# A graph attention layer: v of groups 2 to 14 as seven block products

## The chip, the cores and the metric

The kernel runs on one core of one Trainium2 chip. The metric is the device time of one execution in microseconds, as the median of several runs. A core has TensorE (PE, with its weight loads shown as PEld), VectorE (DVE), ScalarE (ACT), GpSimd (POOL) and SyncE (SP, which here only issues transfers). Each works through its own instructions in order, and they wait for one another on semaphores.

## The reference

x is 128 graphs of 64 nodes with 512 features, adj their adjacency (integers), and there are three weights of 512 x 512:

```python
output = einsum('bni,io->bno', x, weight)
q = einsum('bni,io->bno', x, wq)
k = einsum('bni,io->bno', x, wk)
alpha = einsum('bno,bmo->bnm', q, k)
alpha = maximum(alpha, 0) * (adj != 0)
alpha = softmax(alpha, axis=1)
out = layernorm(x + einsum('bnm,bmo->bno', alpha, output))
```

## The kernel before

M = wq wk^T is made once, so that the logits of a graph are x M x^T; z is M's side applied to x, and v is x W. The 128 graphs go in G = 16 groups of eight: a group is 512 rows, in R = 4 tiles of 128 (two graphs each). Float32 precision comes from split operands: each matrix is a HIGH part (a cast to the reduced type) and a LOW part (the difference), and every product is made of three: high x high, high x low, low x high (split_product). So each split costs a cast, on ScalarE, and a subtraction, on VectorE or GpSimd.

z of groups 1 to 15 comes from seven products of half-sized blocks instead of eight (Winograd's form of Strassen's scheme). M's sums of blocks are made once. x's four sums t_raw are made for each group by GpSimd (add_t), cast by ScalarE and given low parts by GpSimd (t_part), into t_split. Partial results go from PSUM to parts (keep on ScalarE), are added on (add_up on VectorE), and the four blocks of z are then split: z21 and z12 with their low parts on VectorE, two others (added_part) on GpSimd. v is made plainly: v_tile is 4 chunks x 3 products of 512 columns for each of the four tiles; v_part casts each tile on ScalarE and subtracts on VectorE.

Step g of an engine's program treats several groups at once, in an order written out by hand. TensorE's step g is: z products 1, 2, 6, 5, 7 of group g; attend of tiles 0 and 1 of group g - 1 (the probabilities, as block matrices "blocks", times v); z product 4; attend of tiles 2 and 3; z product 3; v of tile 0; the logits; v of tiles 1, 2 and 3. The attends write the two PSUM banks attended[0] and [1] in turn, so tile 2's waits until tile 0's residual was added. Steps 0, 1, 2 (third=True) and 15 (last) have orders of their own; the others are written as a loop.

VectorE's step g begins with rest(g - 1): fold the logits' two halves and mask them, subtract the maximum, v_part 1, softmax, the low parts of blocks, v_part 2, the two transposes of x's halves of the next group (turn_half), v_part 3, and the mask of the next group (make_mask: the comparison "linked" and a transpose). Then come add_up of z and the residuals, statistics, z21 and z12. ScalarE casts what VectorE and GpSimd need, takes the exponential, and normalises the finished rows in four pieces once GpSimd has made scale and shift. GpSimd's step is turn_low for both halves (the low part of the turned x, after ScalarE's cast of it), then added_part, add_t, t_part and the scales. The whole adjacency (8 transfers) is loaded near the start, and w_raw and wq_raw share SBUF with the rows of x (x_sb). SP's queue issues x in two forms, turned (x_quads, for the next but one group) and in rows (x_sb), and the stores.

## Time and profile before

| | |
|---|---|
| median of 3 runs | 477.71 us (477.53 to 478.22) |
| profiled execution, its own time | 477.36 us |
| its span, first to last instruction | 475.6 us |
| TensorE busy | 462.7 us, 97% of the span |
| VectorE, GpSimd, ScalarE busy | 355.7, 303.5, 242.0 us |
| mean granted clock of TensorE | 0.995 of full speed |

Times in the rows are from the start of the span. A matmul's duration in the trace is that of one going through the array; back to back they overlap, so the pace is read from start to next start. "out<-in" names what an instruction writes and reads; xcount is how many instructions a row merges; the brackets say how long the engine was idle before it and for what.

### The profile page before, as it was taken

What the parts mean: (1) busy time and instruction counts of PE and PEld (TensorE: products, weight loads), DVE (VectorE), ACT (ScalarE), POOL (GpSimd) and SP (SyncE); (2) the same over time, 40 slices, a digit from 0 to 9 for tenths busy, and PEclk for the clock granted to TensorE, in tenths of its full rate; (3) what the DMA queues carried; (4) which work ended last, traced back from release to release, by engine and by line L of the source; (5) the groups of instructions that cost most, each with busy time, mean ns of one, the idle gap of its engine ahead of it and who ended that gap; (6) DMA issues with size and microseconds to landing.
All of it is one profiled execution on the core that took longest, in us unless ns stands there. A gap on an engine that the chain in (4) does not pass through costs nothing.

```text
span 475.6 us, 8012 instructions
## 1 busy us (share of the span) xinstructions
PE 462.7 (97%) x2875; PEld 415.7 (87%) x2875; DVE 355.7 (75%) x597; ACT 242.0 (51%) x400; POOL 303.5 (64%) x266
## 2 busy tenths in 40 slices
PE   7999899999999999999999999999999999999994
PEld 5888899988899898989989898999989898998974
DVE  4676898849778867778887767687778768777656
ACT  4454435655563645455474455547455555645242
POOL 1105788966949395784939588593948759393213
PEclk9999999999999999999999999999999999999998
DMA  8999040726236071624408062541707153402122
GB/s 201 250 169 263 2 90 0 178 88 173 95 72 195 8 192 67 176 88 97 167 25 239 0 181 83 110 154 41 224 0 192 73 137 128 176 1 106 71 88 90
DMA packets 70883, 55.84 MB, mean 117 GB/s; under 512 B 18640, under 2 KB 53456, under 8 KB 70864
## 3 DMA queue, kind: packets, MB, share of 16 engines
q1 hardware_dynamic: 70416, 55.19, 42.2%
q10 hardware_dynamic: 448, 0.39, 0.3%
q8 instruction: 12, 0.20, 0.2%
q14 instruction: 7, 0.06, 0.0%
HBM read 38.80 MB, written 16.78 MB: 117 GB/s over the span
## 4 chain that ended last, share of the span: by engine, by line
PE 85%; DVE 4%; POOL 3%; ACT 3%; SPq 2%; issue 2%; DMA 1%; POOLq 0%; DVEq 0%; ACTq 0%
PE product L307 62%; PE raw_logits L347 8%; PE attended L381 8%; PE raw_logits L349 3%; DMA x_sb<-in_L_gnn_wq 1%; ACT x_sb L569 1%; PE raw_logits L307 1%; PE attended L307 1%; POOL xT L1050 1%; SPq L200 1%; POOL t_raw L1091 1%; SPq L204 1%; POOL t_split L1095 1%; DVE probs L869 1%; DVE linked L836 0%
## 5 line engine op out<-in xcount | busy, mean ns | idle before, releaser
L307 PE MATMUL product<-w_split,xT 128*128 128x512 f32 (+1 forms) x780 | 182.5, 389 | 1.0 <-DVE xT L724 1.0
L307 PEld LDWEIGHTS product<-w_split,xT 128*128 128x128 f32 x780 | 142.8, 188 | 30.0 <-DVE xT L724 1.4
L1050 POOL TENSOR_TENSOR xT<-halfT,xT 128x1024 fp32r<-128x1024 f32 x30 | 73.2, 2462 | 120.6 <-ACT xT L504 120.6
L307 PE MATMUL product<-t_split,m_split 128*128 128x256 f32 x720 | 91.7, 283 | 0.9 <-ACT parts L540 0.8
L307 PEld LDWEIGHTS product<-t_split,m_split 128*128 128x128 f32 x720 | 89.3, 191 | 3.1 <-ACT parts L540 1.7
L1095 POOL TENSOR_TENSOR t_split<-t_raw,t_split 128x512 fp32r<-128x512 f32 x60 | 85.2, 1441 | 1.9 <-ACT t_split L557 1.9
L307 PEld LDWEIGHTS product<-xT,m_split 128*128 128x128 f32 x588 | 77.6, 191 | 4.7 <-issue 0.6
L307 PE MATMUL product<-xT,m_split 128*128 128x256 f32 (+1 forms) x588 | 80.6, 292 | 0.2 <-DVE v L746 0.2
L569 ACT ACTIVATE x_sb<-x_sb,shift,rstd 128x512 f32<-128x512 f32 x63 | 46.6, 807 | 48.2 <-POOL shift L1068 48.1
L807 DVE TENSOR_TENSOR x_sb<-attended,x_sb 128x512 f32<-128x512 f32 x60 | 39.0, 683 | 37.5 <-PE attended L381 37.5
L347 PE MATMUL raw_logits<-xT,zT 128*128 128x256 f32 x256 | 60.0, 331 | 0.0
L746 DVE TENSOR_TENSOR v<-product,v 128x512 fp32r<-128x512 f32 x63 | 42.9, 681 | 21.5 <-ACT v L562 21.2
L349 PE MATMUL raw_logits<-xT,zT 128*128 128x128 f32 x256 | 56.9, 222 | 0.0
L545 ACT CAST zT<-parts 128x512 fp32r<-128x512 f32 x45 | 28.0, 622 | 54.4 <-DVE parts L780 54.3
L349 PEld LDWEIGHTS raw_logits<-xT,zT 128*128 128x128 f32 x256 | 49.0, 191 | 0.6
L557 ACT CAST t_split<-t_raw 128x512 fp32r<-128x512 f32 x60 | 35.8, 621 | 26.9 <-POOL t_raw L1091 26.8
L347 PEld LDWEIGHTS raw_logits<-xT,zT 128*128 128x128 f32 x256 | 48.2, 188 | 0.6
L1074 POOL TENSOR_TENSOR zT<-parts,zT 128x512 fp32r<-128x512 f32 x30 | 39.0, 1301 | 15.0 <-ACT zT L545 15.0
L381 PE MATMUL attended<-v,blocks 128*128 128x512 f32 x180 | 46.6, 394 | 1.3 <-DVE blocks L877 1.3
L540 ACT COPY parts<-product 128x512 f32<-128x512 f32 x45 | 26.4, 587 | 33.9 <-PE product L307 33.9
L562 ACT CAST v<-product 128x512 fp32r<-128x512 f32 x63 | 36.3, 581 | 11.8 <-PE product L307 11.4
L812 DVE BATCH_NORM_STATS2 stats<-x_sb 128x6 f32<-128x512 f32 x63 | 41.6, 682 | 0.0
(84 smaller groups left out, 513.6 us busy)
## 6 DMA issues: line engine op xcount, KB each, us to landing
x_sb<-in_x SPq DMA_DIRECT2D x16, 1024.0 KB, 5.2
x_quads<-in_x SPq DMA_DIRECT2D x60, 256.0 KB, 4.4
out<-x_sb SPq DMA_DIRECT2D x15, 1024.0 KB, 7.2
adj_sb<-in_adj SPq DMA_DIRECT2D x8, 256.0 KB, 4.4
t_raw<-in_L_gnn_wk SPq DMA_DIRECT2D x16, 64.0 KB, 3.7
x_sb<-in_L_gnn_wq SPq DMA_DIRECT2D x2, 512.0 KB, 5.1
out<-x_sb SPq DMA_DIRECT2D x4, 256.0 KB, 2.2
x_sb<-in_L_gnn_weight SPq DMA_DIRECT2D x6, 128.0 KB, 4.0
```

Of the source, the lines that this page charges most:

```text
L307: mm = nc.tensor.matmul(bank, stationary(c, s), moving(c, t), start=(starts and c == 0 and s == t), stop=(c == last and s == LOW), skip_gr ...
L347: nc.tensor.matmul(raw_logits[:, r], zT[:, c, HIGH, rows], xT[:, slot, c, :, rows], start=(c == 0), stop=False)
L349: mm = nc.tensor.matmul(raw_logits[:, r, HIGH], zT[:, c, LOW, rows], xT[:, slot, c, HIGH, rows], start=False, stop=(c == C - 1))
L381: mm = nc.tensor.matmul(attended[r % 2][:], blocks[:, s, r, :], v[:, r, t, :], start=(s == t), stop=(s == LOW))
L562: nc.scalar.copy(v[:, r, HIGH, :], product[bank][:]).then_inc(v_high, 1)
L569: nc.scalar.activation(x_sb[:, slot, r, :], x_sb[:, slot, r, :], ACT.Identity, bias=shift[:, r:r + 1], scale=rstd[:, r:r + 1]).then_inc(no ...
L746: return nc.vector.tensor_tensor(split[:, LOW, :], whole, split[:, HIGH, :].bitcast(F32), ALU.subtract)
L807: nc.vector.tensor_tensor(x_sb[:, slot, r, :], attended[r % 2][:], x_sb[:, slot, r, :], ALU.add).then_inc(residual_added, 1)
L812: nc.vector.bn_stats(stats[:, r, :], x_sb[:, slot, r, :]).then_inc(stats_ready, 1)
L1050: nc.gpsimd.tensor_tensor(xT[:, slot, h * H:(h + 1) * H, LOW, :], halfT[:, h], xT[:, slot, h * H:(h + 1) * H, HIGH, :].bitcast(F32), ALU.s ...
L1074: nc.gpsimd.tensor_tensor(z_block(LOW, J, n), two_rows(parts[:, 3 + i]), z_block(HIGH, J, n).bitcast(F32), ALU.subtract).then_inc(z_low_po ...
L1095: nc.gpsimd.tensor_tensor(t_split[:, i, :, LOW, :], t_raw[:, i], t_split[:, i, :, HIGH, :].bitcast(F32), ALU.subtract).then_inc(t_low, 1)
```

## The change

v of groups 2 to 14 is made by seven block products too. Their left factors are x's own blocks and the sums in t_split that z already uses; their right factors are W's blocks and four sums of them, made and split once near the start (add_w, w_sum_part). W is stored by blocks now. A group's v is 7 products x 2 row halves x 2 chunks x 3 = 84 matmuls of 256 columns, in place of 4 x 4 x 3 = 48 of 512. Logits of tiles 0 and 1 stand after v product 6, those of tiles 2 and 3 after v product 7, and v products 2, 3 and 4 behind them. Groups 0, 1 and 15 keep the plain v.

The copies, adds and splits of v's parts go as z's: keep_v and v_added_part on ScalarE, add_up_v, v21_part and v12_part on VectorE, v_added_part on GpSimd. Much is moved: ScalarE's exponential and block casts go to the start of the next step; its normalising goes between keeps of v; the turned halves are transposed at the end of VectorE's step; GpSimd makes the scales ahead of the t_parts. The adjacency comes group by group into two slots (load_adj, eight transfers each).

```diff
-        w_split = sb("w_split", [P, C, 2, D], F32R)
+        w_split = sb("w_split", [P, 8, H, 2, W], F32R)
...
-        adj_sb = sb("adj_sb", [P, G * R, N], I32)
+        adj_sb = sb("adj_sb", [P, 2 * R, N], I32)
...
+        FANCY = 2
+        V_ORDER = (1, 5, 6, 7, 2, 3, 4)
+        W11, W12, W21, W22 = range(4)
+        V_LEFT_SUM = {7: 0, 6: 1, 5: 2, 3: 3}
+        W_SUMS = (7, 5, 6, 4)
+        V_RIGHT = {1: W11, 2: W21, 3: W22, 4: 4, 5: 5, 6: 6, 7: 7}
+        def v_bank(k):
+            return attended[0] if k == 2 else attended[1] if k in (5, 3) else product[3]
+        def v_place(k, g):
+            return 7 * (g - FANCY) + V_ORDER.index(k) + 1
...
+            def load_adj(g):
+                slot = g % 2
+                if g > 1:
+                    sp.wait_ge(compared, g - 1)
+                for t in range(TB):
+                    for h in range(N // Q):
+                        for k in range(N // Q):
+                            sp.dma_start(adj_sb[(t * 2 + h) * Q:(t * 2 + h + 1) * Q, slot * R:(slot + 1) * R, k * Q:(k + 1) * Q],
+                                         adj_blocks[t, h, k, :, g * R:(g + 1) * R]).then_inc(adj_loaded[slot], 16)
...
-            for g in range(G - 1):
-                if g + 3 < G - 1:
-                    load_turned(g + 3)
-                store(g)
+            load_adj(2)
+            for g in range(1, G):
                 if g + 2 < G:
-                    load_rows(g + 2)
+                    load_adj(g + 2)
+                if g + 2 < G - 1:
+                    load_turned(g + 2)
+                store(g - 1)
+                if g + 1 < G:
+                    load_rows(g + 1)
...
+            def v_product(g, slot, k):
+                for i in range(H):
+                    def left(c, s):
+                        if k in V_LEFT_SUM:
+                            return t_split[:, V_LEFT_SUM[k], c, s, i * P:(i + 1) * P]
+                        r = H + i if k == 4 else i
+                        return xT[:, slot, c if k == 1 else H + c, s, r * P:(r + 1) * P]
+                    mm = split_product(v_bank(k)[:, i * W:(i + 1) * W], left, lambda c, s: w_split[:, V_RIGHT[k], c, s, :],
+                                       chunks=range(H), starts=k in (1, 2, 5) and i == 0, last=H - 1, goes_on=True)
+                mm.then_inc(v_done, 1)
...
+            def attend(g, r, plain):
+                if r == 0 and plain:
                     pe.wait_ge(v_low, R * g + R)
+                elif r == 0:
+                    pe.wait_ge(v_block_low, 2 * (g - FANCY) + 2)
+                    pe.wait_ge(v_block_low_pool, 2 * (g - FANCY) + 2)
...
+                if not second:
+                    v_product(g, slot, 1)
+                    pe.wait_ge(residual_added, R * g)
+                    v_product(g, slot, 5)
+                    pe.wait_ge(v_kept, 3 * (g - FANCY) + 1)
+                    v_product(g, slot, 6)
+                    logits_of(g, slot, tiles=(0, 1))
+                    pe.wait_ge(v_kept, 3 * (g - FANCY) + 2)
+                    v_product(g, slot, 7)
+                    logits_of(g, slot, tiles=(2, 3))
+                    v_product(g, slot, 2)
+                    pe.wait_ge(v_added, 3 * (g - FANCY) + 1)
+                    v_product(g, slot, 3)
+                    pe.wait_ge(v_kept, 3 * (g - FANCY) + 3)
+                    v_product(g, slot, 4)
+                    return
...
+            def w_sum_part(n):
+                act.wait_ge(w_added, n + 1)
+                k = W_SUMS[n]
+                nc.scalar.copy(w_split[:, k, :, HIGH, :], w_sum_raw(k)).then_inc(w_sums_high, 1)
...
+            def keep_v(g, i, k):
+                act.wait_ge(v_done, v_place(k, g))
+                nc.scalar.copy(parts[:, i], product[3][:]).then_inc(v_kept, 1)
+            def v_added_part(g, i, place, n, j):
+                act.wait_ge(v_added, 3 * (g - FANCY) + i + 1)
+                nc.scalar.copy(v_block(HIGH, n, j), two_rows(parts[:, place])).then_inc(v_block_high, 1)
+            def v21_part(g):
+                act.wait_ge(v_done, v_place(4, g))
+                nc.scalar.copy(v_block(HIGH, 1, 0), two_rows(product[3][:])).then_inc(v_block_high, 1)
             def normalise_tile(slot, r):
                 nc.scalar.activation(x_sb[:, slot, r, :], x_sb[:, slot, r, :], ACT.Identity, bias=shift[:, r:r + 1],
@@ -582,11 +693,14 @@
             tile_part(3, 2)
             w_part(2)
             w_part(3)
+            for n in range(3):
+                w_sum_part(n)
...
+                    act.wait_ge(probs_ready, g + 1)
+                    for t in range(TB):
+                        nc.scalar.copy(blocks[t * N:(t + 1) * N, HIGH, :, t * N:(t + 1) * N],
+                                       probs[t * N:(t + 1) * N]).then_inc(blocks_high, 1)
                 if first:
                     m_sums_part(0)
@@ -623,7 +747,11 @@
...
                         added_part(g, 0, 0, 0)
@@ -649,23 +777,39 @@
                         for r in (2, 3):
                             normalise_tile(slot, r)
                         added_part(g, 2, 0, 1)
-                        t_parts(T_ORDER)
                     else:
                         keep(g, 0, 1)
+                        v_added_part(g - 1, 2, 5, 0, 1)
+                        blocks_part(g - 1)
                         if not last:
                             turn_part(0)
+                        keep(g, 1, 6)
+                        if not last:
                             turn_part(1)
-                        keep(g, 1, 6)
                         added_part(g, 0, 0, 0)
                         keep(g, 2, 7)
                         added_part(g, 1, 1, 1)
                         z21_part(g)
-                        if not last:
-                            t_parts(T_ORDER[0:2])
                         added_part(g, 2, 0, 1)
-                        if not last:
-                            t_parts(T_ORDER[2:4])
+                    if not second and not last:
+                        keep_v(g, 0, 1)
+                        keep_v(g, 1, 6)
+                        t_part(g + 1, 1)
+                        act.wait_ge(shift_ready, g)
+                        for r in (0, 1):
+                            normalise_tile(1 - slot, r)
+                        keep_v(g, 2, 7)
+                        t_part(g + 1, 0)
+                        t_part(g + 1, 2)
+                        act.wait_ge(out_ready, R * g)
+                        v_added_part(g, 0, 4, 1, 1)
+                        for r in (2, 3):
+                            normalise_tile(1 - slot, r)
+                        act.wait_ge(v_done, v_place(3, g))
+                        t_part(g + 1, 3)
+                        v_added_part(g, 1, 3, 0, 0)
+                        return
...
-                act.wait_ge(shifted, g + 1)
-                nc.scalar.activation(logits[:], logits[:], ACT.Exp).then_inc(exp_ready, 1)
+                exp(g)
...
-                elif not first and not second:
-                    v_part(g, 2)
-                    v_part(g, 3)
...
+            def add_up_v(g, place, k, kept):
+                dve.wait_ge(v_done, v_place(k, g))
+                dve.wait_ge(v_kept, 3 * (g - FANCY) + kept + 1)
+                nc.vector.tensor_tensor(parts[:, place], v_bank(k)[:], parts[:, kept], ALU.add).then_inc(v_added, 1)
+            def v21_part(g):
+                dve.wait_ge(v_block_high, C * (g - FANCY) + 3)
+                nc.vector.tensor_tensor(v_block(LOW, 1, 0), two_rows(product[3][:]), v_block(HIGH, 1, 0).bitcast(F32),
+                                        ALU.subtract).then_inc(v_block_low, 1)
+            def v12_part(g):
+                dve.wait_ge(v_block_high, C * (g - FANCY) + 4)
+                nc.vector.tensor_tensor(v_block(LOW, 0, 1), two_rows(parts[:, 5]), v_block(HIGH, 0, 1).bitcast(F32),
+                                        ALU.subtract).then_inc(v_block_low, 1)
...
+            def add_w():
+                dve.wait_ge(w_low, H)
+                dve.wait_ge(w_low_pool, C - H)
+                nc.vector.tensor_tensor(w_sum_raw(7), w_raw_block(1, 1), w_raw_block(0, 1), ALU.add).then_inc(w_added, 1)
+                nc.vector.tensor_tensor(w_sum_raw(5), w_raw_block(0, 0), w_raw_block(0, 1), ALU.subtract).then_inc(w_added, 1)
+                dve.wait_ge(w_added, 2)
+                nc.vector.tensor_tensor(w_sum_raw(6), w_sum_raw(7), w_raw_block(0, 0), ALU.subtract).then_inc(w_added, 1)
+                dve.wait_ge(w_added, 3)
+                nc.vector.tensor_tensor(w_sum_raw(4), w_raw_block(1, 0), w_sum_raw(6), ALU.subtract).then_inc(w_added, 1)
+            def w_sum_part(n):
+                dve.wait_ge(w_sums_high, n + 1)
+                k = W_SUMS[n]
+                nc.vector.tensor_tensor(w_split[:, k, :, LOW, :], w_sum_raw(k), w_split[:, k, :, HIGH, :].bitcast(F32),
...
+            add_w()
...
-            def rest(g, last):
-                fold_and_mask(g)
-                subtract_max(g)
-                v_part(g, 1)
-                softmax(g, False)
-                blocks_part(g)
-                v_part(g, 2)
-                if not last:
-                    turn_half(g + 1, 0)
-                    turn_half(g + 1, 1)
-                v_part(g, 3)
-                make_mask(g + 1)
+            def rest_of_second():
+                fold_and_mask(1)
+                subtract_max(1)
+                v_part(1, 1)
+                softmax(1, False)
+                blocks_part(1)
+                v_part(1, 2)
+                turn_half(2, 0)
+                turn_half(2, 1)
+                v_part(1, 3)
+                make_mask(2, 1, 0)
+                add_up(2, 0, 2, 0)
+            def rest(g, half, slot):
+                fold_and_mask(g - 1)
+                add_up_v(g - 1, 3, 2, 0)
+                subtract_max(g - 1)
+                add_up_v(g - 1, 5, 3, 1)
+                softmax(g - 1, False)
+                v21_part(g - 1)
+                blocks_part(g - 1)
+                dve.wait_ge(v_block_low_pool, 2 * (g - FANCY))
+                add_up(g, 0, 2, 0)
+                v12_part(g - 1)
+                make_mask(g, half, slot)
...
+            def step(g, half, slot, third=False, turns=True, last=False):
+                if third:
+                    rest_of_second()
+                else:
+                    rest(g, half, slot)
                 dve.wait_ge(x_loaded[1 - slot], 16 * (half + slot))
-                for r in (0, 1):
-                    add_residual(g - 1, 1 - slot, r)
+                add_residual(g - 1, 1 - slot, 0)
+                add_up(g, 1, 5, 2)
+                add_residual(g - 1, 1 - slot, 1)
                 take_stats(g - 1, 1 - slot, 0)
-                add_up(g, 1, 5, 2)
-                take_stats(g - 1, 1 - slot, 1)
+                z21_part(g)
                 for r in (2, 3):
                     add_residual(g - 1, 1 - slot, r)
-                z21_part(g)
                 add_up(g, 2, 3, 1)
-                for r in (2, 3):
+                for r in range(1, R):
                     take_stats(g - 1, 1 - slot, r)
                 dve.wait_ge(stats_ready, R * g)
                 z12_part(g)
                 aggregate(range(R))
-                if not last:
-                    v_part(g, 0)
+                if last:
+                    return
+                if turns:
+                    turn_half(g + 1, 0)
+                    turn_half(g + 1, 1)
+                dve.wait_ge(z_low_pool, 2 * (g - 1) + 2)
+                add_up_v(g, 4, 5, 2)
...
+            def v_added_part(g, i, place, n, j):
+                pool.wait_ge(v_block_high, C * (g - FANCY) + i + 1)
+                nc.gpsimd.tensor_tensor(v_block(LOW, n, j), two_rows(parts[:, place]), v_block(HIGH, n, j).bitcast(F32),
+                                        ALU.subtract).then_inc(v_block_low_pool, 1)
...
-                    for i in T_ORDER[0:2]:
-                        t_part(g + 1, i)
                 scales()
                 if not last:
-                    for i in T_ORDER[2:4]:
+                    for i in T_ORDER[0:3]:
                         t_part(g + 1, i)
+                    v_added_part(g, 0, 4, 1, 1)
+                    t_part(g + 1, T_ORDER[3])
+                    v_added_part(g, 1, 3, 0, 0)
```

## Rows read from the trace of the kernel before

**Rows 1.** The page: the chain that ended last, by engine and by line

```profile
PE 85%; DVE 4%; POOL 3%; ACT 3%; SPq 2%; issue 2%; DMA 1%; POOLq 0%; DVEq 0%; ACTq 0%
PE product L307 62%; PE raw_logits L347 8%; PE attended L381 8%; PE raw_logits L349 3%; DMA x_sb<-in_L_gnn_wq 1%; ACT x_sb L569 1%; PE raw_logits L307 1%; PE attended L307 1%; POOL xT L1050 1%; SPq L200 1%; POOL t_raw L1091 1%; SPq L204 1%;
```

**Rows 2.** Busy time by stretch, the fourth step and a steady one

```profile
core 0: us, PE busy (x) PEld busy (x) DVE busy (x) ACT busy (x) POOL busy (x), PEclk, DMA share, GB/s
105.23:134.45 29.22, 28.30 (x176) 25.12 (x177) 23.23 (x40) 15.59 (x27) 19.82 (x16) 1.00 0.37 109
216.97:244.47 27.50, 27.50 (x177) 25.03 (x176) 22.65 (x36) 14.60 (x24) 19.61 (x16) 1.00 0.42 114
```

**Rows 3.** Timeline of TensorE: start, length, instruction

```profile
205.05 0.28 PE L347 MATMUL raw_logits<-xT,zT 128*128 128x256 f32 x1
...
208.70 8.44 PE L307 MATMUL product<-w_split,xT 128*128 128x512 f32 x36
216.97 3.04 PE L307 MATMUL product<-xT,m_split 128*128 128x256 f32 x24
219.84 4.48 PE L307 MATMUL product<-t_split,m_split 128*128 128x256 f32 x36
224.16 1.55 PE L381 MATMUL attended<-v,blocks 128*128 128x512 f32 x6
225.55 1.59 PE L307 MATMUL product<-t_split,m_split 128*128 128x256 f32 x12
```

**Rows 4.** Groups by line, whole span: busy, mean ns, idle before

```profile
L540 ACT COPY parts<-product 128x512 f32<-128x512 f32 x45 | 26.4, 587 | 33.9 <-PE product L307 33.9
...
L780 DVE TENSOR_TENSOR parts<-product,parts 128x512 f32<-128x512 f32 x45 | 30.3, 674 | 1.5 <-PE product L307 0.9
```

**Rows 5.** Timeline of VectorE and ScalarE from fold to blocks

```profile
208.90 1.41 DVE L846 TENSOR_REDUCE logits<-raw_logits 64x256 f32<-64x512 f32 x2 [1.62 <-PE raw_logits L349]
...
212.18 0.95 DVE L858 TENSOR_TENSOR logits<-logits,neg_max 128x256 f32<-128x256 f32 x1
...
214.98 0.42 DVE L869 TENSOR_TENSOR probs<-logits,inverse 128x256 f32<-128x256 f32 x1
215.44 0.83 ACT L686 CAST blocks<-probs 64x256 fp32r<-64x256 f32 x2 [1.51 <-DVE probs L869]
215.87 0.87 DVE L877 TENSOR_TENSOR blocks<-probs,blocks 64x256 fp32r<-64x256 f32 x2 [0.47 <-ACT blocks L686]
```

**Rows 6.** z12's line (ns, min/median/max), and one z12 in the timeline

```profile
L790 DVE TENSOR_TENSOR zT<-parts,zT x15: 691/1403/1825, 65.4 to 451.9; 128x512 fp32r<-128x512 f32 x15
...
204.08 1.33 POOL L1091 TENSOR_TENSOR t_raw<-halfT,t_raw 128x512 f32<-128x512 f32 x1
204.51 1.45 DVE L790 TENSOR_TENSOR zT<-parts,zT 128x512 fp32r<-128x512 f32 x1
```

**Rows 7.** Timeline: turned halves and the comparison, in two steps

```profile
219.22 2.00 ACT L504 CAST xT<-halfT 128x1024 fp32r<-128x1024 f32 x2
220.35 4.83 POOL L1050 TENSOR_TENSOR xT<-halfT,xT 128x1024 fp32r<-128x1024 f32 x2 [7.50 <-ACT xT L504]
220.38 2.53 DVE L836 TENSOR_SCALAR linked<-adj_sb 128x256 f32 x1
...
247.79 0.27 DVE L836 TENSOR_SCALAR linked<-adj_sb 128x256 f32 x1
247.85 4.85 POOL L1050 TENSOR_TENSOR xT<-halfT,xT 128x1024 fp32r<-128x1024 f32 x2 [7.58 <-ACT xT L504]
```

**Rows 8.** Timeline: GpSimd's scales, ScalarE's normalising, end of add_t

```profile
208.31 0.21 POOL L1056 TENSOR_TENSOR var_eps<-moments,eps 128x4 f32<-128x4 f32 x1
...
210.20 2.94 ACT L569 ACTIVATE x_sb<-x_sb,shift,rstd 128x512 f32<-128x512 f32 x4 [3.65 <-POOL shift L1068]
...
232.77 3.00 POOL L1095 TENSOR_TENSOR t_split<-t_raw,t_split 128x512 fp32r<-128x512 f32 x2
```

**Rows 9.** Timeline of the start: W's low parts, wq's first cast

```profile
11.24 2.56 POOL L1045 TENSOR_TENSOR w_split<-x_sb,w_split 128x512 fp32r<-128x512 f32 x2 [8.87 <-ACT w_split L520]
...
16.14 0.59 ACT L512 CAST zT<-raw_logits 128x512 fp32r<-128x512 f32 x1 [4.53 <-PE raw_logits L389]
```

More of the change, by code:

```diff
@@ L446, in step @@
                 pe.wait_ge(turned_low, halves_before(g) + 2)
-                pe.wait_ge(v_low, R if second else R * g - R + 2)
+                plain = second or third
+                if plain:
+                    pe.wait_ge(v_low, R if second else R * g - R + 2)
                 z_product(g, slot, 1)
@@ L625, in step @@
                     act.wait_ge(logits_ready, g)
-                    act.wait_ge(v_ready, R * g)
+                    if second or third:
+                        act.wait_ge(v_ready, R * g)
+                    else:
+                        v21_part(g - 1)
+                        exp(g - 1)
                     if second:
@@ L683, in step @@
                     act.wait_ge(blocks_cleared, 1)
-                act.wait_ge(probs_ready, g + 1)
-                for t in range(TB):
-                    nc.scalar.copy(blocks[t * N:(t + 1) * N, HIGH, :, t * N:(t + 1) * N],
-                                   probs[t * N:(t + 1) * N]).then_inc(blocks_high, 1)
+                blocks_part(g)
                 if first:
@@ L904, in _ @@
             tile_part(0, 3)
-            for j in range(C):
+            for j in range(C - 1):
                 m_part(j)
+            w_sum_part(0)
+            w_sum_part(1)
+            m_part(C - 1)
             def turn_half(g, h, first=False):
```

113 lines of the change are left out of this document (67 added, 46 removed).

## The prediction

> **What bounds the kernel now.** I read the chain that ended last first: TensorE's own work is 85% of it, and one line, the split products, 62% [rows 1]. Then the busy time by stretch. A steady step takes 27.50 us from one z product 1 to the next, and TensorE is busy in all of it, at granted clock 1.00, the upper level of 2.4 GHz; VectorE has 22.65, GpSimd 19.61 and ScalarE 14.60 [rows 2]. Eleven of the fifteen steps with a group ahead of them are like that (134.45 to 436.97 us is 302.5, or 11 x 27.50); the fourth takes 29.22 because TensorE stands still in it [rows 2]. So instructions removed from TensorE are worth their pace, as long as the three others keep up; that second half is what has to be worked out.
>
> The timeline gives TensorE's pace as start to next start. 36 products of 512 columns from 208.70 to 216.97 are 229.7 ns each; 24 of 256 columns from 216.97 to 219.84 are 119.6 ns; six of an attend take 1.39 us; the logits 208.70 - 205.05 = 3.65 us [rows 3]. The sum is 48 x 0.2297 + 84 x 0.12 + 2 x 1.39 + 3.65 = 27.5 us, the whole step.
>
> **The change on TensorE.** v loses 48 products of 512 columns (11.03 us) and gains 7 x 2 x 2 x 3 = 84 of 256 columns. They have z's shape and operands of z's kind, so z's own pace is the price: 84 x 0.1196 = 10.05 us, or 10.08 at the pace of 36 of them from 219.84 to 224.16 [rows 3]. That is 0.95 us less per group; 0.92 with the sum's roundings. 13 groups: 12.0 us, and a step of 26.6 us. The weight loads rise by 36 a group, but z's stretches already have one load for each 256 columns at that same pace. The Trainium skill (TensorE: Matmul & The Clock Gate, Back-to-back issue gap) prices an isolated warm matmul at columns / 2.4 + 2.5 ns, 215.8 and 109.2 ns; by it the saving would be an estimated 1.19 us a group, 15.4 in all. The rows here are slower, 229.7 and 119.6, and they decide.
>
> **The other engines by count.** ScalarE: four copies of v out, three keeps (0.587) and four block casts (of the same size) in: +1.8 us. VectorE: four subtractions out, three adds (0.674) and two subtractions in: +0.7. GpSimd: two more of a shape that took 1.33, +2.7 [rows 4, 6]. Against 14.6, 22.65 and 19.6 in a step of 26.6 none is full. What can go wrong is order.
>
> **Where it gets tight.** Offsets below are from the start of z product 1. By the paces the attends of the group before want to start at 7.20, the second pair at 10.03, z product 7 at 5.76. Before, the logits of a group ended 15.46 us ahead of its attend (208.70 to 224.16, [rows 3]). Now only v products 2, 3 and 4 lie behind them: 4.32 + 7.20 = 11.52 us. The chain from the fold at 208.90 to the blocks' low parts at 216.74 took 7.84 [rows 5]. New in it are an add of v ahead of the maximum (0.6, but the exponential waits for v product 4's cast on ScalarE anyway), v21's subtraction (0.6, half of it under ScalarE's cast), the add of z and v12's subtraction (0.6 + 0.69). So v12 would be done 0.2 + 7.84 + 0.2 + 0.6 + 0.7 = 9.5 us after the logits; 2.0 us to spare.
>
> But these VectorE operations don't always take their short time. Where GpSimd has an operation in flight, one whose two inputs both lie in SBUF waits for its end: the subtraction of the maximum took 0.95 us beside 0.42 for the product of the same shape that makes the probabilities [rows 5]; z12 took 0.69 at its shortest and 1.45 with a GpSimd operation begun 0.43 us ahead of it [rows 6]; and so does the adjacency comparison, which has one input: 2.53 us when GpSimd's 2.4 us subtraction began 0.03 us ahead, 0.27 us when it came 0.06 us behind [rows 7]. The Trainium skill (SBUF — State Buffer, SBUF: two separate sides) calls this an exclusive lock for the whole instruction between GpSimd and a VectorE operation with two SBUF inputs or in a two-port mode; by that, the trace agrees.
>
> The change puts v12, which reads parts and v, both SBUF, where GpSimd's first turned-half subtraction becomes ready. Both hang on the probabilities. GpSimd: ScalarE's two block casts (0.83 + 0.04), then the cast of the half and its signal (219.22 to 220.35 = 1.13) [rows 5, 7]: 2.0 us behind the probabilities' end. VectorE: v21 0.60, two blocks of 0.45, the add 0.60, gives 2.13; where a 0.42 us operation lets the next in 0.08 us early, as the 0.68 ones do, 1.9. A dead heat. If VectorE is first, GpSimd waits 0.5 us and no product waits: 26.6 us. If GpSimd is first at time S, v12 ends 2.96 later (2.42 - 0.15 + 0.69; in [rows 6] too z12's 0.69 began 0.14 ahead of GpSimd's recorded end); behind it waits the comparison, which meets the second half's subtraction: end S + 5.5, transpose S + 6.0, first residual S + 6.65, second, with z's add now between them, S + 7.85 (each of the last three some 0.6 from start to start). TensorE at S = 4.4 to 5.1: the first attends 0.2 to 0.9 late, the third another 0.9 (it waits for the first residual), the fourth 0.5. A lost heat costs 1.6 to 2.3 us, more than the 0.92 saved.
>
> Also a loop outside TensorE: from the first half's subtraction at 220.35 to the last of GpSimd's differences at 232.77 is 12.4 us, the scales up to ScalarE's normalising (208.31 to 210.20) 1.9 [rows 7, 8]; two normalisations (0.74 each) and a keep on ScalarE 2.1, add 0.6, fold to probabilities 6.5 to 7.5, then 2.0 to 2.7: 25.5 to 27.2 around, against 26.6. I allow 0.2 us a step for it: 12 x 0.2 = 2.4 us lost; bounds 0 and 0.6.
>
> **The start, adjacency and queues.** VectorE's three first sums of W wait for GpSimd's low parts (end 13.80, [rows 9]), then ScalarE's three casts come ahead of the cast of wq, which began at 16.14 [rows 9]: 13.85 + 3 x 0.67 + 0.6 = 16.5, so 0.4 us late, on the path. ScalarE's fourth cast is 0.6 us ahead of wk's: between nothing and 0.6 more. The four low parts on VectorE lie in its waits for m and first z; uncovered they would be 2.8. I take +0.5, between 0 and 1.5. SP's eight small adjacency transfers a group wait for the comparison of the group two before and stand ahead of the turned load and of the store, which wait for later events: free; they have a step to land. The fourth step's 1.7 us of stall [rows 2] may stay, go or double: 0, between -1.7 and +1.7.
>
> Sum: -12.0 + 2.4 + 0.5 = -9.1 us. The profiled execution took 477.36 us (span 475.6), the median of three is 477.71, 0.35 us more; from the median, 468.6 us.
>
> **Rivals.** (1) GpSimd wins the heat in twelve steps, groups 3 to 14: 477.7 - 12.0 + 0.5 + 12 x 1.75 = 487; with most lost steps at 2.3, 494. For it: by the longer spacing it leads by 0.13 us, and GpSimd is at work without a gap when the probabilities are formed, which delays them and gives ScalarE no reason to be late. Against: where nothing delays them, ScalarE comes late from keep and v12's cast by 0.2 us and the heat turns; before, the comparison's heat went both ways [rows 7]. It decides from about two steps in five lost. (2) The heat alternates, or the outer loop is 27.0 to 27.5: 472 to 480. (3) The new products wait for weight loads, as PEld would be busy all the time: 477. Against it speaks z's own pace [rows 3].
>
> **Numbers.** VectorE first in nearly all steps: 0.44, 468.6, own range 464.5 to 472. The mix: 0.20, about 476. GpSimd first: 0.32, about 487. Weight loads: 0.04. The two heats are so near that 0.05 us of signal decides; I give the side on which TensorE, whose paces I know best, remains the bound. About 0.2% (1 us) is what a measurement of this kernel can tell from no change. Faster 0.52, same 0.07, slower 0.41. Range 465 to 490: it leaves out the best of the first case and the worst of the first rival.
>
> **What would show it.** Right: starts of z product 1 26.6 to 26.8 us apart, TensorE never idle in a step, v12 at 0.7 us or up to 1.4, v's 84 products in 10.1 us. Rival 1: v12 near 2.9 us, the comparison near 2.5, TensorE waiting for the residuals ahead of the third attend, 28.3 us or more. The start: wq's first cast 0.4 us later than 16.14. What would make me wrong is above all that heat, then a keep of z or v that ScalarE reaches late.

## The result: 4.4 us faster, half of what was forecast

The changed kernel takes 473.59 us (473.44 to 473.96, median of 4 runs), and the kernel before took 477.97 us beside it (477.53 to 479.01, 4 runs): ratio 0.9906, 95% interval 0.9893 to 0.9918. The forecast was 468.6, 9.1 us less than before. The direction and the range (465 to 490) held; of the gain only half came. The profiled execution took 473.96 us, its span is 472.0 us (before 475.6), and the mean granted clock is 0.997.

The chain that ended last, on the page of the changed kernel, answers to [rows 1]:

```profile
PE 72%; DVE 13%; POOL 6%; ACT 3%; issue 3%; DMA 1%; SPq 1%; POOLq 0%; DVEq 0%; ACTq 0%
PE product L362 41%; PE attended L362 12%; PE raw_logits L415 7%; PE attended L452 7%; PE raw_logits L417 3%; POOL xT L1251 2%; POOL t_raw L1298 2%; DVE linked L1007 2%; PE raw_logits L362 1%; DVE v L933 1%; DMA x_quads<-in_x 1%; DVE halfT L849 1%; ACT x_sb L680 1%; DVE blocks L1048 1%; DVE probs L1040 1%
```

TensorE had 85% of the chain and has 72% now; VectorE went from 4 to 13%, GpSimd from 3 to 6%. So the end is set by TensorE only in part. Stretch by stretch (columns as in [rows 2]; the steps of groups 2, 3, 4, 8 and 14):

```profile
79.03:106.75 27.72, 27.12 (x213) 26.05 (x212) 23.74 (x35) 18.37 (x30) 24.40 (x24) 1.00 0.58 148
106.75:135.44 28.69, 27.38 (x215) 26.10 (x213) 25.27 (x38) 16.27 (x28) 22.95 (x19) 1.00 0.51 143
135.44:162.04 26.60, 26.60 (x215) 26.09 (x213) 22.03 (x36) 16.01 (x27) 22.29 (x19) 1.00 0.41 105
242.41:269.36 26.95, 26.84 (x215) 26.12 (x213) 23.92 (x37) 15.95 (x27) 22.95 (x19) 1.00 0.43 120
404.13:433.30 29.17, 27.64 (x215) 26.16 (x213) 23.62 (x38) 16.60 (x28) 23.42 (x20) 1.00 0.26 89
```

From group 3 on there are three kinds of step. Two take 26.60 us with TensorE busy in all of it: the price forecast. One takes 26.81, and seven 26.95 to 26.97. Two, of groups 3 and 14, take 28.69 and 29.17. The timeline of group 3's step shows why (start, length, instruction, idle before it):

```profile
111.22 0.69 DVE L917 TENSOR_TENSOR parts<-product,parts 128x512 f32<-128x512 f32 x1
111.80 5.20 POOL L1251 TENSOR_TENSOR xT<-halfT,xT 128x1024 fp32r<-128x1024 f32 x2 [2.30 <-ACT xT L596]
111.83 2.92 DVE L933 TENSOR_TENSOR v<-parts,v 128x512 fp32r<-128x512 f32 x1
114.67 2.48 DVE L1007 TENSOR_SCALAR linked<-adj_sb 128x256 f32<-128x256 int32 x1
114.80 1.66 PE L452 MATMUL attended<-v,blocks 128*128 128x512 f32 x6 [0.69 <-DVE v L933]
117.19 0.45 DVE L1010 STREAM_TRANSPOSE mask<-linked 128x256 f32<-128x256 f32 x1
117.55 0.65 DVE L978 TENSOR_TENSOR x_sb<-attended,x_sb 128x512 f32<-128x512 f32 x1
118.26 0.96 PE L452 MATMUL attended<-v,blocks 128*128 128x512 f32 x3 [0.39 <-DVE x_sb L978]
...
119.46 0.97 PE L452 MATMUL attended<-v,blocks 128*128 128x512 f32 x3 [0.23 <-DVE x_sb L978]
```

This is a lost heat as the first rival described it (the prediction calls it a heat when v12 and GpSimd's first subtraction become ready together; whoever comes second waits): v12 (L933) takes 2.92 us, the first attend waits 0.69 us for it, the comparison (L1007) meets the second half's subtraction and takes 2.48, and the third and fourth attends wait for residuals (L978). GpSimd had begun 0.03 us ahead, at 111.80. In group 14's step it is ahead by 0.02 us:

```profile
409.66 5.20 POOL L1251 TENSOR_TENSOR xT<-halfT,xT 128x1024 fp32r<-128x1024 f32 x2 [2.31 <-ACT xT L596]
409.68 2.92 DVE L933 TENSOR_TENSOR v<-parts,v 128x512 fp32r<-128x512 f32 x1
```

A steady step, in which VectorE won the heat by 0.01 us:

```profile
217.33 1.30 POOL L1281 TENSOR_TENSOR v<-parts,v 128x512 fp32r<-128x512 f32 x1
...
217.66 1.26 DVE L1040 TENSOR_TENSOR probs<-logits,inverse 128x256 f32<-128x256 f32 x1
...
220.77 0.57 ACT L637 COPY parts<-product 128x512 f32<-128x512 f32 x1
220.93 0.68 DVE L933 TENSOR_TENSOR v<-parts,v 128x512 fp32r<-128x512 f32 x1
220.94 5.37 POOL L1251 TENSOR_TENSOR xT<-halfT,xT 128x1024 fp32r<-128x1024 f32 x2 [2.31 <-ACT xT L596]
```

v12 takes 0.68 us, and GpSimd's pair of subtractions 5.37 instead of 4.83 [rows 7]: now GpSimd waits. In all ten steps that were not lost v12 took 0.68 and began between 0.04 us ahead of GpSimd and the same hundredth. In eight of the ten the two recorded starts fall in the same hundredth, so that only the durations say who was first. Also, the probabilities (L1040) take 1.26 us, as they meet GpSimd's subtraction of v.

The account, in the spans of the two profiled executions:

| part | before | after | difference |
|---|---|---|---|
| first z product 1 starts | 48.15 | 49.91 | +1.76 |
| from there to group 3's z product 1 | 57.08 | 56.84 | -0.24 |
| twelve steps to group 15's | 331.74 | 326.55 | -5.19 |
| the rest (spans are given to 0.1 us) | 38.63 | 38.70 | +0.07 |
| span | 475.6 | 472.0 | -3.6 |

At 26.60 us the twelve steps would be 319.20; what they have more is 28.69 - 26.60 = 2.09, 29.17 - 26.60 = 2.57, and 326.55 - 319.20 - 4.66 = 2.69 in the other ten, 0.21 in one and some 0.35 in each of seven. The fourth step of before took 29.24 from one z product 1 to the next (105.23 to 134.47), 1.74 more than 27.50, and that stall is gone. So -5.19 is 12 x -0.90 (TensorE's work), -1.74 (the stall), +4.66 (two lost heats) and +2.69 (the loop outside TensorE, "outer loop" from here on).

### The profile page after: what moved, and what is told of

Its sections match the earlier page's. It is cut to its first block, busy times and chain, and to the rows that moved or that the text cites. A ratio compares the mean times of both kernels' runs of the same rounds, so it can differ in the third digit from the quotient of the medians.

```text
span 472.0 us, 9279 instructions
## 1 busy us (share of the span) xinstructions
PE 454.2 (96%) x3343; PEld 429.3 (91%) x3343; DVE 400.5 (85%) x618; ACT 262.7 (56%) x443; POOL 345.4 (73%) x292
## 4 chain that ended last, share of the span: by engine, by line
PE 72%; DVE 13%; POOL 6%; ACT 3%; issue 3%; DMA 1%; SPq 1%; POOLq 0%; DVEq 0%; ACTq 0%
PE product L362 41%; PE attended L362 12%; PE raw_logits L415 7%; PE attended L452 7%; PE raw_logits L417 3%; POOL xT L1251 2%; POOL t_raw L1298 2%; DVE linked L1007 2%; PE raw_logits L362 1%; DVE v L933 1%; DMA x_quads<-in_x 1%; DVE halfT L849 1%; ACT x_sb L680 1%; DVE blocks L1048 1%; DVE probs L1040 1%
## 5 line engine op out<-in xcount | busy, mean ns | idle before, releaser
L1251 POOL TENSOR_TENSOR xT<-halfT,xT 128x1024 fp32r<-128x1024 f32 x30 | 79.3, 2663 | 58.8 <-ACT xT L596 58.8
L1302 POOL TENSOR_TENSOR t_split<-t_raw,t_split 128x512 fp32r<-128x512 f32 x60 | 80.5, 1354 | 20.2 <-ACT t_split L654 20.2
L362 PE MATMUL product<-t_split,m_split 128*128 128x256 f32 x720 | 93.4, 284 | 1.0
L362 PE MATMUL product<-w_split,xT 128*128 128x256 f32 (+1 forms) x468 | 76.7, 314 | 2.8 <-DVE xT L861 1.5
L362 PEld LDWEIGHTS product<-w_split,xT 128*128 128x128 f32 x468 | 66.7, 191 | 8.7 <-DVE xT L861 1.9
L924 DVE TENSOR_TENSOR parts<-attended,parts 128x512 f32<-128x512 f32 x39 | 26.9, 689 | 23.0 <-ACT parts L668 22.6
L1298 POOL TENSOR_TENSOR t_raw<-halfT,t_raw 128x512 f32<-128x512 f32 x30 | 44.5, 1483 | 1.4
L849 DVE STREAM_TRANSPOSE halfT<-x_quads 128x1024 f32<-128x1024 f32 x30 | 35.7, 1223 | 10.8 <-POOL t_raw L1298 9.9
L362 PE MATMUL product<-w_split,t_split 128*128 128x256 f32 x312 | 42.2, 284 | 0.0
L452 PEld LDWEIGHTS attended<-v,blocks 128*128 128x128 f32 x180 | 31.5, 189 | 11.5 <-DVE x_sb L978 4.0
```

Of the source, the lines that this page charges most:

```text
L362: mm = nc.tensor.matmul(bank, stationary(c, s), moving(c, t), start=(starts and c == 0 and s == t), stop=(c == last and s == LOW), skip_gr ...
L452: mm = nc.tensor.matmul(attended[r % 2][:], blocks[:, s, r, :], v[:, r, t, :], start=(s == t), stop=(s == LOW))
L849: nc.vector.transpose(halfT[:, h].rearrange("p b (k a) -> p b k a", a=Q), src.rearrange("p k (b c) -> p b k c", c=Q)[:, h * H:(h + 1) * H] ...
L1251: nc.gpsimd.tensor_tensor(xT[:, slot, h * H:(h + 1) * H, LOW, :], halfT[:, h], xT[:, slot, h * H:(h + 1) * H, HIGH, :].bitcast(F32), ALU.s ...
L1298: nc.gpsimd.tensor_tensor(t_raw[:, i], in0, in1, ALU.subtract).then_inc(t_added, 1)
L1302: nc.gpsimd.tensor_tensor(t_split[:, i, :, LOW, :], t_raw[:, i], t_split[:, i, :, HIGH, :].bitcast(F32), ALU.subtract).then_inc(t_low, 1)
```

## The experiments

Ten kernels ran. Each edits the changed kernel unless it says otherwise, and each time is a median with its ratio to the kernel before on the same chip (477.8 to 478.3 us there).

**1. v12 ahead of the heat.** z's add gives way to v12 in VectorE's order.

```diff
-                add_up(g, 0, 2, 0)
                 v12_part(g - 1)
+                add_up(g, 0, 2, 0)
                 make_mask(g, half, slot)
```

> VectorE's v12 subtraction goes ahead of the add of z, so it is asked for 0.6 us earlier and always before GpSimd's first turned half. Theory A (a lost heat costs 2.1 to 2.2 us, and two of twelve steps lose it): steps 3 and 14 fall from 28.7 and 29.2 us to 26.6 to 27.0, and the time from 473.6 to about 469.3 us. Rival (the two long steps have another cause, or the next wait takes the time back): within 1 us of 473.6.

465.78 us (465.64 to 466.09, 5 runs), ratio 0.9740 (0.9727 to 0.9753). All thirteen v12 take the short time (durations: least, median, most), and the steady step's rows are:

```profile
L933 DVE TENSOR_TENSOR v<-parts,v x13: 692/693/694, 110.8 to 429.6; 128x512 fp32r<-128x512 f32 x13
```

```profile
267.86 0.55 DVE L1040 TENSOR_TENSOR probs<-logits,inverse 128x256 f32<-128x256 f32 x1
...
269.97 0.69 DVE L933 TENSOR_TENSOR v<-parts,v 128x512 fp32r<-128x512 f32 x1
...
270.62 4.83 POOL L1251 TENSOR_TENSOR xT<-halfT,xT 128x1024 fp32r<-128x1024 f32 x2 [2.49 <-ACT xT L596]
```

v12 now begins 0.65 us ahead of GpSimd and is over when GpSimd is ready: neither waits, the pair is back at 4.83. All twelve steps are 26.60 us (106.39 to 425.59 is 319.20). More came than expected, because the 0.35 us a step went too: it had been v12 holding GpSimd up (experiments 6 and 7 size that loop). That is 7.8 us against the changed kernel for two lines exchanged; 7.35 of them are in the twelve steps, and 0.39 is an earlier start of this profile (49.52 instead of 49.91).

**2. VectorE a little later, so that it loses the heat.** One VectorE instruction on four elements a row goes ahead of v12; its result is used nowhere.

```diff
                 add_up(g, 0, 2, 0)
+                nc.vector.tensor_scalar(spare[:], probs[:, 0, 0:R], 1.0, None, ALU.mult)
                 v12_part(g - 1)
```

> One VectorE operation on 4 elements per partition stands ahead of v12 in every step, so v12 comes about 0.1 us later and GpSimd is first in all twelve steps. Theory A: v12 takes 2.9 us everywhere, the attends and the waits for the residuals stall TensorE, each of the ten steps that won the heat by 0.01 to 0.04 us takes 28.7 to 29.2 instead of 26.6 to 26.95: 473.6 + 10 x 2.2 = 495 us. Rival (the steps would find another order and absorb it): under 478.

486.77 us (486.52 to 487.33, 4 runs), ratio 1.0183 (1.0167 to 1.0198). The steps in the loop take 28.26 to 28.30 us, and a step shows the signature:

```profile
252.50 5.21 POOL L1253 TENSOR_TENSOR xT<-halfT,xT 128x1024 fp32r<-128x1024 f32 x2 [2.54 <-ACT xT L597]
252.54 2.93 DVE L934 TENSOR_TENSOR v<-parts,v 128x512 fp32r<-128x512 f32 x1
255.39 2.47 DVE L1008 TENSOR_SCALAR linked<-adj_sb 128x256 f32<-128x256 int32 x1
255.71 1.61 PE L453 MATMUL attended<-v,blocks 128*128 128x512 f32 x6 [0.47 <-DVE v L934]
```

This small instruction costs 13 us. In the steps of groups 3 and 14 it is held for 2.40 us itself:

```profile
422.21 5.29 POOL L1253 TENSOR_TENSOR xT<-halfT,xT 128x1024 fp32r<-128x1024 f32 x2 [2.54 <-ACT xT L597]
422.25 2.40 DVE L1119 TENSOR_SCALAR spare<-probs 128x4 f32<-128x4 f32 x1
```

The time is that of the first rival in the forecast (487, steps of 28.3), and less than I expected of this run: a lost heat costs about 28.28 - 26.60 = 1.68 us in a steady step, and nothing of the outer loop's 0.35 comes on top.

**3. ScalarE: the keep of z product 6 ahead of the first half's cast.** Theory B said that in a steady step of the changed kernel z product 7 waits for that keep (220.77, above); theory C said that the outer loop sets the 26.95 and grows by the move.

```diff
+                        keep(g, 1, 6)
                         if not last:
                             turn_part(0)
-                        keep(g, 1, 6)
-                        if not last:
                             turn_part(1)
```

> ScalarE keeps z product 6 ahead of its cast of the first turned half. Theory B (the 0.35 us by which a steady step of 26.95 us exceeds TensorE's 26.60 is z product 7 waiting for that keep, nothing else): steps of 26.6, and all heats won because GpSimd's half comes 0.6 us later: 473.6 - 8 x 0.35 - 4.3 = 466.5 us. Theory C (the 26.95 us are a loop that does not pass through TensorE: first half's subtraction, add_t, scales, normalising, keep of v product 7, fold, probabilities, block casts, cast of the half): the loop grows by the keep's 0.6 us, steps of about 27.5; with the two heats won 473.6 + 11 x 0.55 - 4.3 = about 475 us.

471.78 us (471.48 to 471.96, 4 runs), ratio 0.9865 (0.985 to 0.988), between the 466.5 and the 475 of the two theories. All heats are won, since the cast and so GpSimd come later:

```profile
247.32 0.68 DVE L932 TENSOR_TENSOR v<-parts,v 128x512 fp32r<-128x512 f32 x1
247.93 2.55 POOL L1250 TENSOR_TENSOR xT<-halfT,xT 128x1024 fp32r<-128x1024 f32 x1 [2.92 <-ACT xT L596]
```

But the steps alternate between 26.95 and 27.2, 27.07 on the mean of the ten in the loop (133.26 to 403.99): theory B falls. The 26.95 aren't a wait for the keep. C's loop is lengthened by the whole move: GpSimd begins 2.63 us behind the probabilities instead of 2.02, 0.61 more. C expected 27.5 because it added this to 26.95, in which GpSimd's wait for v12 is contained, and that wait is nearly gone here (the pair takes 4.92, not 5.37). On the 26.37 that experiments 6 and 7 give for the undisturbed loop the sum comes out: 26.37 + 0.61 + 0.09 = 27.07.

**4. ScalarE: keep_v of product 7 ahead of the normalising,** which shortens the outer loop.

```diff
+                        keep_v(g, 2, 7)
                         act.wait_ge(shift_ready, g)
                         for r in (0, 1):
                             normalise_tile(1 - slot, r)
-                        keep_v(g, 2, 7)
```

> ScalarE keeps v product 7 ahead of its wait for the scales and the first two normalisations. Theory C (outer loop): the loop is cut, the fold starts 0.6 us earlier, as soon as the logits are done, and steps fall from 26.95 to 26.6: 473.6 - 8 x 0.35 = 470.8 us, plus or minus 2.2 us for each heat that changes hands. Theory B predicts the same sign only if z product 7's keep comes earlier too; a rival (normalising later delays the stores and the rows of x) would show SP's loads late and 474 or more.

486.35 us (485.84 to 486.81, 5 runs), ratio 1.0168 (1.0154 to 1.0182): steps of 28.28, every heat lost. The timeline says by what:

```profile
249.73 0.54 DVE L1040 TENSOR_TENSOR probs<-logits,inverse 128x256 f32<-128x256 f32 x1
249.94 1.49 POOL L1281 TENSOR_TENSOR v<-parts,v 128x512 fp32r<-128x512 f32 x1
...
250.94 1.22 DVE L1048 TENSOR_TENSOR blocks<-probs,blocks 64x256 fp32r<-64x256 f32 x2
...
252.49 5.21 POOL L1251 TENSOR_TENSOR xT<-halfT,xT 128x1024 fp32r<-128x1024 f32 x2 [1.06 <-ACT xT L596]
252.80 2.65 DVE L933 TENSOR_TENSOR v<-parts,v 128x512 fp32r<-128x512 f32 x1
```

The probabilities are short now (0.54), but GpSimd's subtraction of v comes 0.2 us behind them and meets the low parts of the blocks instead: 1.22 where it was 0.86. That delays VectorE alone, so v12 is 0.31 us late.

**5. Both edits, 1 and 4,** to see whether the heat was all that was wrong with 4.

> The keep of v product 7 first (which alone gave 486.4 us, with v12 waiting 2.65 us in every step) together with v12 first. Theory A (that version lost only by the heat): steps of 26.60 and the time of v12 first, 465.8 us, within 0.7. Rival (the later normalising costs by itself): 470 us or more.

465.91 us (465.59 to 466.44, 5 runs), ratio 0.9747 (0.9732 to 0.9762), steps of 26.60. It was. With TensorE as the bound, the shorter loop brings nothing.

**6. Edit 1 and two spare powers on GpSimd (1.98 us) ahead of the scales.** This lengthens the outer loop alone.

```diff
             def scale_of(n, tiles):
+                for i in range(2 if tiles == slice(0, R) else 0):
+                    nc.gpsimd.tensor_tensor(spare[:, i], eps[:], minus_half[:], ALU.pow)
```

> v12 first as in the first experiment (465.8 us, steps of 26.60), and GpSimd makes two spare powers of about 1.0 us each ahead of the scales in every step, so the scales come 2 us later. Theory C (there is a loop outside TensorE through the scales, the normalising, the keep of v product 7, the fold and the casts, and it is only some 0.5 to 1 us shorter than TensorE's 26.60): steps of 27.6 to 28.1 us, 465.8 + 12 x 1.0 to 1.5 = 478 to 484 us. Rival (the scales lie off the path, the loop has room): within 1 us of 465.8.

489.59 us (489.38 to 490.69, 4 runs), ratio 1.0249 (1.0229 to 1.0269). The twelve steps average 28.26 us: 1.66 of the 1.98 us arrive, so the loop had 0.3 us to spare at 26.60, and not the 0.5 to 1 that I had expected. The time is above the 478 to 484 expected also because the step of group 2, which is not among the twelve, takes 30.88 us instead of 27.79.

**7. The same with one power (1.00 us),** to tell a loop from a wait that jumps.

> v12 ahead of z's add, as in the best version's order, and one spare power (1.0 us) on GpSimd ahead of the scales in place of two (2.0 us, which gave 489.6 and steps of 28.25). It sizes how much room the loop outside TensorE has left at 26.60. If the room is above 1 us: 466, steps of 26.60. If it is about 0.3 us, as the run with two powers says (28.25 = 26.60 + 2.0 - 0.3, if all of the rest arrives in the step): steps of 27.25 to 27.35, and 12 or 13 x 0.7 = 8 to 9 us over 465.8, so about 474.5. If what two powers cost was one wait that jumps (a lost heat elsewhere): 26.60 or 28.25 and nothing between.

475.43 us (475.05 to 475.60, 5 runs), ratio 0.9947 (0.9934 to 0.9961). The twelve steps average 27.38 us (106.69 to 435.19 is 328.50), 0.78 over 26.60, with v12 at 0.69 throughout. One microsecond more of loop gives 0.78, two give 1.66: it is a loop, and not a wait that jumps. The ten steps written as a loop give its length: they average 27.37 us here and 28.34 in experiment 6, and less the 1.00 and 1.98 that is 26.37 and 26.36 in edit 1's order.

**8. Edit 1, and W's sums moved.** GpSimd makes the sums and their low parts instead of VectorE, and ScalarE's four casts stand in its idle time instead of ahead of wq's cast.

```diff
-            for n in range(3):
-                w_sum_part(n)
             wq_part(0)
...
-            w_sum_part(3)
+            w_sum_part(0)
             wk_part(1)
...
             wk_part(2)
+            w_sum_part(1)
...
-            for j in range(H, C):
-                m_part(j)
+            m_part(H)
+            w_sum_part(2)
+            w_sum_part(3)
+            m_part(C - 1)
```

> v12 first, and W's sums and their low parts are made by GpSimd, which is idle from 14 to 40 us, with ScalarE's four casts put where it waits for m's products. Theory D (the sums of W on VectorE and ScalarE delay m by what lies ahead of wq's and wk's parts, 0.8 to 1.2 us, and z of group 1 by 1.4): z product 1 of group 1 starts near 48.2 instead of 49.5 us, and the time is 464.5 us. Rival (the start is later because of where W's and x's transfers land, not of the sums): 465.8 us.

465.33 us (465.20 to 465.62, 5 runs), ratio 0.9737 (0.9722 to 0.9751). The first z product 1 starts at 48.92 us instead of 49.52: neither 48.2 (theory D) nor unchanged. The gain over experiment 1 is 0.45 us by the medians and 0.1 by the ratios, as the two ran on different chips; both are within what the measurement can tell. It has the lowest time of all kernels here.

**9. The kernel before with the adjacency alone by group,** the load placed behind load_turned(g + 3).

```diff
             for g in range(G - 1):
                 if g + 3 < G - 1:
                     load_turned(g + 3)
+                if g + 2 < G:
+                    load_adj(g + 2)
                 store(g)
```

> The kernel before with one part of the change alone: the adjacency comes group by group into two slots, eight transfers a group. Theory (the transfers are small and have a step to land): no change, within 1 us of the kernel before. Rival (SP's queue gets longer and the turned loads or stores come later, or the start gains by 1.8 MB less): 1 us or more to either side.

558.44 us (557.62 to 559.33, 5 runs), ratio 1.1691 (1.1672 to 1.1710). The chief wait that before does not have (in total, times, longest):

```profile
DVE linked L846 <- DMA adj_sb<-in_adj: 98.3, 12, 8.9
```

This is my order's fault and not the part's: load_turned(g + 3) waits in SP's queue until group g + 3's halves are turned, and in that kernel's order group g + 2's mask comes right behind them. The transfers that it needs can't be issued earlier, so each step waits for their whole way. For group 6's mask:

```profile
216.02 2.36 DVE L722 STREAM_TRANSPOSE halfT<-x_quads 128x1024 f32<-128x1024 f32 x2
...
218.41 1.92 SPq L238 DMA_DIRECT2D x_quads<-in_x  x4
220.37 3.81 SPq L256 DMA_DIRECT2D adj_sb<-in_adj  x8
...
226.84 0.29 DVE L846 TENSOR_SCALAR linked<-adj_sb 128x256 f32<-128x256 int32 x1 [7.89 <-DMA adj_sb<-in_adj]
```

Such steps take 34.0 to 34.5 us. The waits are not all of it: TensorE's granted clock is 0.90 in these steps (0.926 over the execution, 0.995 before), and its own work in a step takes about 30 us instead of 27.5.

**10. The same with load_adj(g + 2) ahead of load_turned(g + 3).**

> The kernel before with one part of the change alone: the adjacency by group in two slots, with a group's eight transfers now issued ahead of the load of the turned x, as the change has them, and not behind it. Theory A (the part costs nothing in itself, and the 98 us of waiting in the run before this one were the queue's order): 477 to 479 us, steps of 27.50, no wait of the comparison for the adjacency. Theory B (the small transfers themselves are slow, or disturb those of x): still 3 us or more above the kernel before, with waits of the comparison or of the turned halves for a transfer.

477.74 us (477.37 to 478.06, 11 runs), ratio 0.9996 (0.9987 to 1.0005). By group, the adjacency costs nothing, and its place in the queue was worth 81 us. (The change issues a group's adjacency one group earlier still.) The fourth step's stall is in this kernel too (105.69 to 134.93 is 29.24), so the adjacency isn't what removed it.

## Why the forecast was off by half

- **TensorE's price held.** Forecast 26.6 us a step; 26.60 wherever nothing else waits. That is 0.90 less than 27.50, as z's own pace said; the estimate of 1.19 that I worked out from the Trainium skill's Back-to-back issue gap (TensorE: Matmul & The Clock Gate) is not seen. The thirteenth group, number 2, gave little of its 0.92: the stretch up to group 3's z product 1 is 0.24 shorter, 0.16 of it in its own step, where the third and fourth attends wait 0.36 and 0.23 us for residuals.
- **The step that failed: "VectorE first in nearly all steps", with no lost heat in the sum.** It was first in ten of twelve steps, but by 0.00 to 0.04 us, and the two lost ones cost 2.09 and 2.57 us over 26.60, 4.66 together (the second 2.22 over its neighbours' 26.95). The forecast named the heat and gave the price of losing it, 1.6 to 2.3; the sum had none. The exchange in experiment 1 removed both losses. What I had argued for VectorE was that ScalarE would be late. In eleven steps of twelve it wasn't: GpSimd and VectorE are both ready 2.0 us behind the probabilities, and hundredths decide. In the other, group 4's, ScalarE's casts of the blocks come 0.3 us later, but VectorE's low parts of the blocks wait for those same casts: both engines are ready 2.3 us behind, and VectorE gained 0.04. So the argument was wrong in itself, and that ten heats were won was luck and not its merit. The measured 473.6 lies outside the range that went with this case (464.5 to 472); nearest to what happened was rival 2, the mix of won and lost heats with a slower loop (472 to 480, about 476, chance 0.20).
- **"GpSimd waits 0.5 us and no product waits" was wrong as well.** GpSimd's first subtraction lies in the outer loop. With its pair at 5.37, the loop read in the changed kernel is 193.98 to 207.40 (to the scales) 13.4, to the normalising 1.9, to the add of v 2.0, to the end of the probabilities 7.6, to the subtraction 2.0: 26.95 us. Without that delay of 0.54 it is 26.4 (experiments 6 and 7, and 3). My bounds, 25.5 to 27.2, held, and so did the sum (2.4 forecast, 2.69 measured); but the 0.35 a step is one more price of the heat, paid when it is won.
- **The fourth step's stall, taken as unchanged,** went: -1.74. That hid a third of the losses. The trace of before shows what it was: in that step TensorE's z products wait three times for ScalarE's keeps, 1.7 us in all by its weight loads, the longest time because both casts of the turned halves stand ahead of the keep:

```profile
109.55 2.18 ACT L504 CAST xT<-halfT 128x1024 fp32r<-128x1024 f32 x2 [0.93 <-DVE halfT L712]
...
111.62 0.58 ACT L540 COPY parts<-product 128x512 f32<-128x512 f32 x1
...
112.26 1.70 PE L307 MATMUL product<-t_split,m_split 128*128 128x256 f32 x12 [0.47 <-ACT parts L540]
```

  The change transposes the halves at the end of the step before and puts this keep between the two casts, and in experiment 1 no product waits in that step. That this order removed the stall is likely, but no run shows it by itself; the adjacency did not.
- **The start was mis-sized.** Forecast +0.5, bounds 0 and 1.5; +1.76 in the profile of the changed kernel. wq's first cast comes at 17.37 instead of 16.14 [rows 9], 1.2 us late instead of 0.4:

```profile
14.79 0.69 DVE L959 TENSOR_TENSOR x_sb<-x_sb 128x512 f32<-128x512 f32 x1 [0.57 <-POOL w_split L1246]
...
15.52 1.95 ACT L617 CAST w_split<-x_sb 128x512 fp32r<-128x512 f32 x3 [3.01 <-DVE x_sb L959]
...
17.37 0.58 ACT L604 CAST zT<-raw_logits 128x512 fp32r<-128x512 f32 x1
```

  The profiles take this apart. GpSimd's low parts of W end at 14.69 instead of 13.80: +0.89. They hang on a transfer of x, for which VectorE waits ahead of this transpose, at 9.50 instead of 8.40:

```profile
9.50 1.31 DVE L854 STREAM_TRANSPOSE halfT<-x_quads 128x512 f32<-128x512 f32 x2 [0.49 <-DMA x_quads<-in_x]
```

  In the seven other kernels with the change's start the transpose begins between 8.29 and 9.23 and the low parts end between 13.80 and 14.50. From there to wq's first cast it is 2.7 us in all eight of these kernels and was 2.34: +0.34, W's sums, forecast as 0.4. From that cast to the first z product 1 it is 32.5 to 32.6 and was 32.01: +0.53, for which the forecast had nothing to 0.6 (the fourth cast), and up to 2.8 for W's low parts if they lay uncovered. So some 0.9 us is the change's own, of which moving the sums in experiment 8 won back 0.5, and the other 0.89 is that late transfer, the latest of all profiles. In the seven others the first z product 1 comes at 49.12 to 49.73, 1.0 to 1.6 behind before's 48.15.
- **Rival 1** (487 us) is what experiments 2 and 4 measured, at 486.8 and 486.4. Its threshold was forecast at two steps in five lost. An estimate from the runs: between every heat lost (484.6 us of span) and none lost with the drift (472.0 - 4.66 = 467.3) lie 17 us, and before, at 475.6, is reached at about half of them; at the 2.3 each that the two single losses cost, four of twelve would do.
- **Rival 3** (weight loads): no. TensorE is busy through all of a 26.60 us step, with its weight loads at 26.1.
- **The lock.** The Trainium skill (SBUF — State Buffer, SBUF: two separate sides) has GpSimd and a VectorE instruction with two SBUF inputs exclude each other, whoever starts first; the traces agree in both directions: v12 0.68 or 2.92, GpSimd's pair 4.83 or 5.37.

In one sum: -10.80 - 0.24 (TensorE) - 1.74 (stall) + 4.66 (lost heats) + 2.69 (loop) + 1.76 (start) + 0.07 = -3.6 us of span. By the medians it is -4.4: the changed kernel's profiled execution (473.96) lies 0.37 above its median, and that of before (477.36) 0.61 below its own.

What stays open is why those two steps lost. They are the two, of the twelve, that are written out ahead of and behind the loop; the ten inside it all won. VectorE is slower there by hundredths: v12 comes 2.05 us behind the probabilities' end, in the steady ones 2.02. The same 0.03 us stands between these two steps and their neighbours in experiments 3 and 7, so it isn't chance. It arises at the first of the two low parts of the blocks, which begins some 0.02 later behind the same cast and takes 0.01 longer. The blocks' pair takes 0.87 (group 14) against 0.86 (group 8):

```profile
408.17 0.87 DVE L1048 TENSOR_TENSOR blocks<-probs,blocks 64x256 fp32r<-64x256 f32 x2
```

```profile
246.41 0.86 DVE L1048 TENSOR_TENSOR blocks<-probs,blocks 64x256 fp32r<-64x256 f32 x2
```

Why instructions written out should start hundredths later than the same in a loop, no run here shows.

## What to carry to other kernels

When two engines that exclude each other become ready within 0.1 us, don't forecast the winner: price the loss in full and, before anything else, look for a neighbour in the order to exchange so that one is over when the other comes. The winner's price counts too, if the loser lies in a loop through the other engines. A queue's order is part of a transfer's cost: put a load ahead of any entry that waits for something later than the load's own use.

## What the runs showed of the hardware

- The heats repeat. The changed kernel's runs lie within 0.5 us of one another, and one heat more or less would be some 2 us, so a difference of 0.02 us within a step seems to be decided the same way each time; only one run of each kernel has a trace.
- VectorE's instruction on 128x4 elements was held for 2.40 us by a GpSimd subtraction begun 0.04 us ahead (experiment 2): an instruction this small is held as long as a large one.
- The comparison with one input takes 0.27 us alone [rows 7], and 1.9 to 2.5 us in the steady steps of the changed kernel and of experiments 1 and 2; that cost nothing until the residuals waited for it. In the loop of experiment 3, where it begins 0.01 us ahead of GpSimd, it takes 0.28.
